# Router logits from the residual, and the weights' maximum over partitions by a store and a load

## The edit

The router's logits are computed from the residual itself: the router's weights are centred (their mean over the 256 features taken off), the product is multiplied by the token's reciprocal standard deviation, kept by `keep_rs2`, and the bias added. TensorE turns `x1s` in place of the normalised rows, and ScalarE's normalisation moves to the end of its step. The maximum of the weights over the partitions is no longer GpSimd's: SyncE stores the 128 x 3 maxima to HBM, loads them back broadcast to all partitions, and VectorE reduces them, later in its step than before.

```diff
@@ SyncE
+            def spread_wmax(it):
+                sp.wait_ge(wmax_ready, it + 1)
+                sp.dma_start(wtop.rearrange("a (p m) -> (a p) m", p=P), wmax[:]).then_inc(wtop_stored, 16)
+                wait_apart(sp, wtop_stored, 16 * it + 16)
+                after(sp, wmaxa_ready, it)
+                sp.dma_start(wtops[:].rearrange("p q m -> p (q m)"), wtop.to_broadcast([P, P * 3])).then_inc(wtop_loaded, 16)
...
             def step(q, k):
                 here = Group(q, k)
+                if k % 2 == 1 and here.exists(NG):
+                    spread_wmax(here.pair)
                 if Group(q, k + 2).exists(NG):
                     load_x(Group(q, k + 2))
@@ GpSimd
-            def max_over_partitions(e):
-                wait_apart(pool, wmax_ready, e + 1)
-                v.partition_all_reduce(wmaxa[:], wmax[:], P, RMAX).then_inc(wmaxa_ready, 1)
...
-                    if here.exists(NG):
-                        max_over_partitions(here.pair)
@@ ScalarE
-                v.activation(xn2T[c][:], ps_t2[:].rearrange("p (h k t) -> p h k t", h=H, k=KD), ACT.Copy)\
-                    .then_inc(xn2T_ready, 1)
+                v.activation(x1T[c][:], ps_t2[:].rearrange("p (h k t) -> p h k t", h=H, k=KD), ACT.Copy)\
+                    .then_inc(x1T_ready, 1)
...
-                if old.exists(NG):
-                    norm2(old, 0)
-                    norm2(old, 1)
-                    norm2(old, 2)
-                    norm2(old, 3)
                 if k % 2 == 0 and Group(q, k - 4).exists(NG):
                     gate_exp(Group(q, k - 4))
...
                     split_weights(here.pair, 2)
+                if old.exists(NG):
+                    norm2(old, 0)
+                    norm2(old, 1)
+                    norm2(old, 2)
+                    norm2(old, 3)
@@ VectorE
+            v.tensor_tensor(wgc[:], wg_sb[:], banks[7][:, D:D + NE].unsqueeze(1).to_broadcast([P, KD, NE]),
+                            ALU.subtract).then_inc(wgc_ready, 1)
...
+            def keep_rs2(g):
+                dve.wait_ge(rstd_ready, g.number + 4)
+                v.tensor_scalar(rkeep[g.pair_slot][:, g.slot2 * G:(g.slot2 + 1) * G], rs2[g.slot2], 1.0 / XS, None, ALU.mult)\
+                    .then_inc(rs2_kept, 1)
...
-                v.scalar_tensor_tensor(out=lg[:], in0=logits, scalar=1.0 / XS, in1=bgb[:], op0=ALU.mult, op1=ALU.add)\
+                v.tensor_tensor(lg2[:], logits, rkeep[g.pair_slot][:].unsqueeze(2).to_broadcast([P, 2 * G, NE]), ALU.mult)\
                     .then_inc(ps_l_read, 1)
                 dve.wait_ge(ps_l_read, it + 1)
+                c4.link(v.tensor_tensor(lg[:], lg2[:], bgb[:], ALU.add))
...
             def weights_scale(it):
                 cw.begin(it)
+                dve.wait_ge(wtop_loaded, 16 * (it + 1))
+                v.tensor_reduce(wmaxa[:], wtops[:].rearrange("p q m -> p m q"), AX_X, ALU.max).then_inc(wmaxa_ready, 1)
...
-                if odd and here.exists(NG):
-                    weights_scale(here.pair)
...
+                if Group(q, k - 2).exists(NG):
+                    keep_rs2(Group(q, k - 2))
                 if here.exists(NG):
                     attention(here)
+                if odd and here.exists(NG):
+                    weights_scale(here.pair)
@@ TensorE
+            for k in range(KD):
+                last = v.matmul(banks[7][:, D:D + NE], means[:], wg_sb[:, k, :], start=(k == 0), stop=(k == KD - 1),
+                                skip_group_check=True)
...
-            def turn_xn2(g, c):
-                pe.wait_ge(xn2_ready, G * g.number + H * (c + 1))
-                after(pe, xn2T_ready, NH * g.number + c)
+            def turn_x1(g, c):
+                pe.wait_ge(x1_ready, NH * g.number + c + 1)
+                after(pe, x1T_ready, NH * g.number + c)
...
-                                           rows[g.pair_slot][:, g.slot2 * G + H * c + h, k * P:(k + 1) * P], ident[:])
+                                           x1s[g.slot2][:, H * c + h, k * P:(k + 1) * P], ident[:])
```

More of the change, by code:

```diff
@@ L11 @@
 AX_X = mybir.AxisListType.X
-RMAX = bass.bass_isa.ReduceOp.max
 P = 128
@@ L112, in gat_moe_kernel @@
     w2_v = w2.rearrange("e (k p) n -> e p k n", p=P)
+    wtop = nc.dram_tensor("wtop", [1, P * 3], F32).ap()
     disp = nc.dram_tensor("disp", [PADROW + TP, ROW], F32).ap()
@@ L145, in gat_moe_kernel @@
         wg_sb = sb("wg_sb", [P, KD, NE])
+        wgc = sb("wgc", [P, KD, NE])
+        rkeep = [sb(f"rkeep{i}", [P, 2 * G]) for i in range(2)]
         bg_sb = sb("bg_sb", [1, NE])
@@ L153, in gat_moe_kernel @@
         wmaxa = sb("wmaxa", [P, 3])
+        wtops = sb("wtops", [P, P, 3])
         ebits = sb("ebits", [P, 3], I32)
@@ L189, in gat_moe_kernel @@
         rows = [sb(f"rows{i}", [P, 2 * G, ROW]) for i in range(2)]
-        xn2T = [sb(f"xn2T{i}", [P, H, KD, P]) for i in range(NH)]
+        x1T = [sb(f"x1T{i}", [P, H, KD, P]) for i in range(NH)]
         lg = sb("lg", [P, 2 * G, NE])
@@ L277, in gat_moe_kernel @@
         bgb_ready = sem("bgb_ready")
+        wgc_ready = sem("wgc_ready")
+        rs2_kept = sem("rs2_kept")
         chainw = sem("chainw")
@@ L301, in gat_moe_kernel @@
         t2_done = sem("t2_done")
-        xn2T_ready = sem("xn2T_ready")
+        x1T_ready = sem("x1T_ready")
         lg_done = sem("lg_done")
@@ L317, in gat_moe_kernel @@
         wmaxa_ready = sem("wmaxa_ready")
+        wtop_stored = sem("wtop_stored")
+        wtop_loaded = sem("wtop_loaded")
         wscale_ready = sem("wscale_ready")
@@ L526, in dispatch @@
                                          oob_is_err=False).then_inc(scattered[2 * g.pair_slot + p], 16)
-            def max_over_partitions(e):
-                wait_apart(pool, wmax_ready, e + 1)
-                v.partition_all_reduce(wmaxa[:], wmax[:], P, RMAX).then_inc(wmaxa_ready, 1)
             pool.wait_ge(consts_ready, 4)
             def step(q, k):
-                front2, here, back = Group(q, k + 2), Group(q, k), Group(q, k - 1)
+                front2, back = Group(q, k + 2), Group(q, k - 1)
                 odd = k % 2 == 1
@@ L641, in att_exp, with x1_turned @@
                                  accum_out=asum[:, j:j + 1]).then_inc(aexp_ready, 1)
-            def xn2_turned(g, c):
+            def x1_turned(g, c):
                 act.wait_ge(t2_done, NH * g.number + c + 1)
                 after(act, lg_done, NH * (g.number - 1) + c + 1)
-                v.activation(xn2T[c][:], ps_t2[:].rearrange("p (h k t) -> p h k t", h=H, k=KD), ACT.Copy)\
-                    .then_inc(xn2T_ready, 1)
+                v.activation(x1T[c][:], ps_t2[:].rearrange("p (h k t) -> p h k t", h=H, k=KD), ACT.Copy)\
+                    .then_inc(x1T_ready, 1)
             def gate_exp(g):
@@ L673, in step @@
                 if old.exists(NG):
-                    xn2_turned(old, 0)
+                    x1_turned(old, 0)
                 if here.exists(NG):
@@ L681, in step @@
                 if old.exists(NG):
-                    xn2_turned(old, 1)
+                    x1_turned(old, 1)
                 if front.exists(NG):
@@ L799, in _ @@
             c1, c2 = Chain(dve, chain1, G + 4), Chain(dve, chain2, G + 6)
-            c3, c4, c5, cw = (Chain(dve, chain3, 2), Chain(dve, chain4, 11), Chain(dve, chain5, 5),
+            c3, c4, c5, cw = (Chain(dve, chain3, 2), Chain(dve, chain4, 12), Chain(dve, chain5, 5),
                               Chain(dve, chainw, 5))
@@ L862, in residual @@
                     after(dve, xn2_ready, G * (g.number - 1))
+                    after(dve, t2_done, NH * (g.number - 1))
                     after(dve, x1_stored[p], 16 * (2 * g.q + g.slot4 // 2))
@@ L898, in route @@
                 dve.wait_ge(lg_done, 2 * NH * (it + 1))
+                dve.wait_ge(rs2_kept, 2 * (it + 1))
+                for p in range(2):
+                    after(dve, scattered[2 * g.pair_slot + p], 16 * TOPK * G * g.q)
                 logits = ps_l[:, 0:2 * G * NE].rearrange("p (j e) -> p j e", j=2 * G)
-                v.scalar_tensor_tensor(out=lg[:], in0=logits, scalar=1.0 / XS, in1=bgb[:], op0=ALU.mult, op1=ALU.add)\
+                v.tensor_tensor(lg2[:], logits, rkeep[g.pair_slot][:].unsqueeze(2).to_broadcast([P, 2 * G, NE]), ALU.mult)\
                     .then_inc(ps_l_read, 1)
                 dve.wait_ge(ps_l_read, it + 1)
+                c4.link(v.tensor_tensor(lg[:], lg2[:], bgb[:], ALU.add))
                 c4.link(v.tensor_reduce(m1[:], lg[:], AX_X, ALU.max))
@@ L951, in weights_max @@
                 dve.wait_ge(w_loaded, 48 * (it + 1))
-                if not (isinstance(it, int) and it == 0):
-                    dve.wait_ge(wmaxa_ready, it)
+                after(dve, wtop_stored, 16 * it)
                 v.tensor_reduce(wmax[:], wst[:], AX_X, ALU.max, apply_absolute_value=True).then_inc(wmax_ready, 1)
@@ L1188, in _ @@
             pe.wait_ge(waug_ready, KD)
+            pe.wait_ge(wgc_ready, 1)
             pe.wait_ge(dve_set, 13)
@@ L1240, in turn_xn2 @@
```

(10 more changed lines are left out.)

## The program it belongs to

```python
x = x + gnn(_layernorm(x), adj, W, a)          # 128 x 64 x 256, float32
x = x + ffn(_layernorm(x), Wg, bg, W1, W3, W2)

def gnn(h, adj, W, a):
    Wh = h @ W
    e = leaky_relu(Wh @ a[:256] + swapaxes(Wh @ a[256:], 1, 2), 0.2)
    att = softmax(where(adj > 0.5, e, -9e15), axis=1)
    return elu(att @ Wh)

def ffn(xt, Wg, bg, W1, W3, W2):               # 8 experts, hidden 512
    top_vals, top_idx = top_k(xt @ Wg + bg, 2)
    g = scatter(softmax(top_vals), top_idx)
    return sum_e g[:, e] * ((silu(xt @ W1[e]) * (xt @ W3[e])) @ W2[e])
```

## Baseline

| what | value |
|---|---|
| median of three runs | 985.15 us |
| the profiled execution: own time, span | 985.66 us, 983.9 us |
| busy over the span: TensorE, VectorE, GpSimd, ScalarE | 85%, 64%, 48%, 39% |
| from 200 to 300 us: TensorE, VectorE, GpSimd, ScalarE | 68, 73, 49, 47 us of 100 |
| from 500 to 700 us: TensorE, VectorE, GpSimd, ScalarE | 200, 123, 99, 75 us of 200 |
| granted TensorE clock, 200 to 300 us; 500 to 700 us | 0.76; 1.00 |

### Its profile

The page is one execution under the profiler, slowest core; times in us unless marked ns, Lnnn a source line. Parts: engine busy times, 40 slices in busy tenths (PEclk is TensorE's granted clock), DMA queues, the critical chain, the costliest instruction groups (busy, mean ns, idle before and its releaser), DMA issues.

```text
span 983.9 us, 23565 instructions
## 1 busy us (share of the span) xinstructions
PE 834.6 (85%) x6630; PEld 719.6 (73%) x6631; DVE 625.5 (64%) x1777; ACT 388.5 (39%) x743; POOL 467.6 (48%) x475
## 2 busy tenths in 40 slices
PE   6768664867667426999999999999999999999994
PEld 5556453655546325998899989999989999899983
DVE  3779777677775745476666665666666656666662
ACT  2555444545345313343333333433333333333331
POOL 2112563545535576365544444545444444445444
PEclk9998878958787557999999999999999999999997
DMA  5144442544524246233332332333333333323210
GB/s 171 46 121 127 148 162 87 169 148 152 182 70 140 95 164 198 66 106 97 94 94 84 85 91 90 97 96 96 96 93 93 96 88 102 96 69 105 85 34 1
DMA packets 75424, 104.18 MB, mean 106 GB/s; under 512 B 18926, under 2 KB 57838, under 8 KB 75378
## 3 DMA queue, kind: packets, MB, share of 16 engines
q1 hardware_dynamic: 55026, 51.97, 18.9%
q0 software_dynamic: 19776, 50.63, 15.0%
q10 hardware_dynamic: 576, 1.07, 0.3%
HBM read 60.86 MB, written 46.44 MB: 109 GB/s over the span
## 4 chain that ended last, share of the span: by engine, by line
PE 65%; issue 12%; DVE 9%; POOL 6%; ACT 4%; DMA 2%; SPq 1%; POOLq 0%; ACTq 0%; DVEq 0%
PE bank L1325 12%; PE bank L1327 12%; PE bank L1326 12%; PE bank L1352 6%; PE bank L1353 6%; PE bank L1354 6%; PE bank L1313 3%; POOL disp L524 3%; PE bank L1231 3%; POOL rs L510 2%; ACT rows L610 1%; PE bank L1240 1%; DVE wmax L954 1%; ACT pex L640 1%; DVE st L813 1%
## 5 line engine op out<-in xcount | busy, mean ns | idle before, releaser
L1325 PE MATMUL bank<-rows,wall 128*128 128x256 f16 x1136 | 310.5, 273 | 0.0
L1327 PE MATMUL bank<-rows,wall 128*128 128x256 f16 x1136 | 310.5, 273 | 0.0
L1326 PE MATMUL bank<-rows,wall 128*128 128x256 f16 x1136 | 310.4, 273 | 0.0
L581 POOL DMA_INDIRECT out_dram<-xs,yidx x142 | 143.7, 1012 | 225.3 <-DVE xs L1125 203.1
L574 POOL DMA_INDIRECT xs<-out_dram,yidx x142 | 149.0, 1049 | 73.1 <-issue 40.4
L713 ACT ACTIVATE exh<-xs 128x512 f16<-128x512 f32 x142 | 89.4, 630 | 209.5 <-DVE xs L1110 208.7
L524 POOL DMA_INDIRECT disp<-rows,idx x128 | 134.6, 1052 | 58.5 <-issue 48.1
L1352 PE MATMUL bank<-wall,exh 128*128 x568 | 155.0, 273 | 0.0
L1353 PE MATMUL bank<-wall,exh 128*128 x568 | 155.0, 273 | 0.0
L1354 PE MATMUL bank<-wall,uu 128*128 x568 | 154.9, 273 | 0.0
L1110 DVE SCALAR_TENSOR_TENSOR xs<-bank,tsc,xs 128x512 f32<-128x512 f32 x142 | 106.5, 750 | 44.0 <-ACT xs L707 25.3
(11 more groups left out here) (174 smaller groups left out, 1170.2 us busy)
## 6 DMA issues: line engine op xcount, KB each, us to landing
wst<-in_L_ffn_W_dram SPq DMA_DIRECT2D x24, 512.0 KB
x1s<-disp SPq DMA_DIRECT2D x36, 260.0 KB, 2.9
whs<-disp SPq DMA_DIRECT2D x35, 260.0 KB, 2.9
xs<-in_x_dram SPq DMA_DIRECT2D x16, 512.0 KB, 4.3
out_dram<-x1s SPq DMA_DIRECT2D x16, 512.0 KB, 5.0
xs<-out_dram,yidx POOLq DMA_INDIRECT x142, 2.8
out_dram<-xs,yidx POOLq DMA_INDIRECT x142
adjs<-in_adj_dram SPq DMA_DIRECT2D x16, 128.0 KB, 5.6
```

Source lines behind the costliest of these rows:

```text
L581: v.indirect_dma_start(out_rows, bass.IndirectOffsetOnAxis(ap=yidx[t % 4][:, j:j + 1], axis=0), yr[t % 2][:, j, :], None, bounds_check=T - ...
L1325: v.matmul(dst, hi, xhi[s][:, k, :], start=(k == 0), stop=False)
L1326: v.matmul(dst, hi, xlo[s][:, k, :], start=False, stop=False)
L1327: last = v.matmul(dst, lo, xhi[s][:, k, :], start=False, stop=(k == KD - 1))
```

## Forecast, written ahead of the run

Attention and routing were taken as bound by waits between in-order engines. Per pair -9 + 7 + 1 + 1.2, about nothing (seven pairs 0 to +8 us), and 13 to 16 us gained at the end: 985 + 4 - 15, about 974 us, range 948 to 998.

## On the chip

Slower: a run takes 0.64% more time than it did.

The changed kernel takes 991.36 us (median of 20 runs, 986.49 to 998.51) against 984.86 us (20 runs) of the kernel before: a ratio of 1.0064, with a 95% interval of 1.0049 to 1.0078. It is slower by 0.6%, where 974 us, 1.1% faster, was forecast with a range of 948 to 998 us: the time lies in the range, on the other side of the kernel before.

A forecast was written before the change was run, and what follows sets the result against it.

The forecast's parts named there:

- the two waits that the change takes away: VectorE's waits in a pair: 4.69 us for GpSimd's maximum (odd step), 4.34 us for the exponentials (even step); both expected to go.
- the end of the stage: No x to load there; GpSimd gaps of 4.10 and 7.10 us and a few us more go: 13 to 16 us.
- The other outcome that it named: Store and x load take 11 us in each of seven pairs, end gives 11: about 1006 us; slower had 0.24.
- waits that go, over the seven pairs: VectorE's waits for GpSimd's maximum and the exponentials vanish, some 9 us per pair.
- wait for x, over the seven pairs: VectorE stalls about 7 us per pair, as SyncE loads x behind the maximum, the store and its completion.
- new wait of the reciprocal: VectorE's reciprocal waits about 1 us per pair, since the score maximum comes late.
- new operations of VectorE: VectorE's added operations cost 1.2 us per pair.
- from the last maximum to the first expert tile: Stage end: GpSimd gaps go and the last logits no longer follow the last normalisation, 13 to 16 us gained.
- bound by no single engine: The first 370 us, attention and routing, are bound by waits between in-order engines; a pair takes about 42 us.

## Looking back

### Why the forecast missed

**The main cause.** The changed kernel puts the load of x for two groups ahead behind the weights' maximum in SyncE's in-order list, and VectorE wants that x right after the maximum. VectorE waits 62.1 us for it, 8.9 us in each of seven pairs. With SyncE's load of x moved ahead of the store and nothing else altered, the kernel took 940.94 us, 0.9545 of the kernel before, where the change as made is at 1.0064. With x placed behind the store's issue but ahead of the wait for its completion it took 972.90 us, and the wait was 41.4 us. The expert loop, about 609 us in each of these traces, has no part in it.

**What was right.** The forecast named this mechanism, the two waits that the change takes away (for GpSimd's maximum and for the late exponentials) and the end of the stage as the only place with a clear gain. The other outcome that it named, a stall for x longer than 7 us in each of seven pairs, is the one that came, at 8.9 us and not the 11 it feared. What failed were sizes, and all but one to the same side:

| term | forecast | measured |
|---|---|---|
| waits that go, over the seven pairs | 9 us each, 63 | 27.9 + 21.0 = 48.9 us |
| wait for x, over the seven pairs | 7 us each, 49 | 62.1 us |
| new wait of the reciprocal | 1 us each, 7 | none: 1.0 us from 25 to 345 us, 0.84 of it ahead of the first maximum, as before |
| new operations of VectorE | 1.2 us a pair | 0.67 + 2 x 0.15 + 0.22 = 1.19 us a pair |
| from the last maximum to the first expert tile | 13 to 16 less | 10.6 us less |

The wait for x is the term that turns the sign. Between x behind the store's landing (62.1 us of waits, 991.36 us) and x behind its issue alone (41.4 us, 972.90 us), the forecast's 49 us would stand at about 980 us, an estimate on the line between the two: still faster than before. The terms do not close as a sum, either: 62.1 + 8.3 - 48.9 is 21.5 us over the seven pairs, and from the first to the eighth maximum only 13.9 us were lost (276.8 us before, 290.7 after). VectorE's busy time there grew by 4.6 us, not by the 8.3 of the new operations' durations, and its other idle time fell by 3.9 us.

**The step that failed first: one pair stood for seven.** The 9 us of savings were read from a single pair at 218 to 262 us, with waits of 4.69 and 4.34 us. Over the seven pairs the wait for GpSimd was 1.98, 2.81, 5.36, 4.86, 4.90, 4.69 and 3.28 us, and the wait for the exponentials showed in only five even steps, 2.67 to 6.36 us. Early pairs took 33.0 and 34.1 us before the change, not 42, since GpSimd had little or nothing to dispatch yet; they paid the stall all the same and took 36.6 and 41.9 us after it.

**The second: x was priced at its median landing.** The stall was put together from 2 us for the store, 0.4 for the issue, 4.3 for x and 0.5 beside it. In the traced pair the store and its completion took 2.27 us, the next issue 0.65, and x 6.7. The store was nearly right, x was off by 2.4. The median mixed steps with different transfers beside x. In the changed kernel x landed in 5.8 to 6.7 us in all seven steps with the round trip, and in 3.7 to 3.8 us in the six steps without it (from 50 us on). The residual's store runs beside it in those six too, and in the first two of the seven GpSimd dispatches nothing, yet x took 5.8 and 6.4 us. So neither is needed for the delay; what the slow steps share is the round trip. With the broadcast load issued 3.1 to 3.5 us behind x, x still took 5.4 to 6.3 us in the seven steps, and which of the round trip's two transfers slows it stays open.

**The third: the end.** Two GpSimd gaps, 4.10 us ahead of the reduction and 7.10 us ahead of the power behind it, were to vanish. The second did. The first was exchanged for the round trip: from the end of the last maximum to the first operation on its spread value passed 7.6 us before (311.64 to 319.22) and 7.3 us after (326.93 to 334.24). Most of the gain there is the maximum's: from the last maximum to the first expert tile took 67.2 us before, 59.8 with only the maximum by store and load, 67.5 with only the logits, 56.6 with both.

**How the two halves go together.** The logits' half with GpSimd's maximum kept took 0.9858, the maximum's half alone 1.0086, both 1.0064, and both with x first 0.9545. The logits' half is the gain that the change has; the maximum's half gave more than it cost only where its round trip delayed nothing (it was not run so without the logits). The wait for the exponentials, which the forecast gave to the logits' half, goes with either half: 21.8 us before, 1.8 with the logits alone, 2.1 with the maximum alone. It was GpSimd's doing as well: ScalarE's normalisation, ahead of the exponentials, waited 62.7 us for GpSimd's reciprocal square roots before, and 12.9 us with the maximum alone.

**What the forecast did not see.** It took the stage to be bound by no single engine, and the profile does have GpSimd busy for only 49 of 100 us there. But the gaps around GpSimd's reduction count as idle, and they fill its list. With the logits alone, three later pairs in a row last 39.6 to 40.0 us on GpSimd, 13.2 to 13.4 of them in the two gaps around the reduction, and it waits for no other engine longer than 0.3 us. The exponentials' wait went there, other waits of VectorE came (16.3 us for TensorE, 11.8 for ScalarE), and 14 us were gained. In the kernel before it was nearly so: in the two pairs from 183.5 to 267.6 us, outside those gaps, GpSimd's waits for VectorE over 0.3 us were 1.91 and 1.67 us. With both halves and x first the kernel is 31 us faster than with the logits alone (940.94 against 971.72): in the traces 15.5 of them lie in the last four pairs and 10.7 behind the last maximum, the two places where the reduction's gaps had stood on GpSimd's list.

### What to carry to other kernels

When a new wait enters an in-order queue, list what stands behind it in the same step and when each is wanted; here two lines of SyncE's list in the other order are worth 50 us, and turn a loss of 6 us into a gain of 45. Price a saving from the sum of its waits over the stage, not from one step, look for the engine whose list has no slack even if its busy share is low, and look at the first rounds of a pipeline apart, where later engines are not yet loaded. Price a transfer by its landing in the step where it would run, with what runs beside it, and not by the median.

### What the runs showed of the hardware

GpSimd's reduction over partitions is 0.38 us long and holds its engine far longer: 5.8 to 6.2 us stand ahead of it where it follows dispatches, and 6.7 to 8.3 us ahead of the power that comes next, in the kernel before and with the logits alone; without the reduction the power follows the last dispatch or VectorE's variances at once. The Trainium skill, "GPSIMD Engine Reference", section "Instruction dispatch", puts the first call to freshly loaded code at about 6 us, with nothing in the profile to show it; the gap ahead of the reduction agrees. The way back is longer still in these traces; that it is such a load too is not shown, though both kernels have sixteen MODIFY_POOL_CONFIG records for the eight reductions.

A store of 1.5 KB and a broadcast load of 192 KB through HBM take 7.3 us from the maximum to its use (2.74 and 4.43 us on the chain), about what GpSimd needed from request to answer there. What the round trip saves is GpSimd's time, not latency.
